# A four-byte tile of an eight-core layer-stack and attention kernel is declared last instead of in the middle

## The diff under test

The declaration of `fed` moves from between `scal` and `fold` to the end of the SBUF tiles. No instruction, wait, semaphore or transfer is added, removed or reordered. The tiles declared between the two places start lower by the room that `fed` took: among them the split weights `win_h`, `win_l`, `wo_h`, `wo_l`, the split activations `uh_all` and `ul_all`, and attention's `xt`, `nt`, `e_own`, `qm`, `kt`, `th`, `h`, `hb`, `o` and `qt`. The tiles declared before it keep their place: `x_res`, `xh`, `xl`, `u_all`, `gate_all`, `yh`, `yl`, `emb`, the raw weights that DMAs fill, `wb_hl`, `wc_h`, `wc_hl` and `zn`.

```diff
@@ -109,7 +109,6 @@
         bias = sb("bias", [P, D])
         planes, protos = sb("planes", [P, P]), sb("protos", [P, S])
         scal = sb("scal", [P, 8])
-        fed = sb("fed", [P, 1])
         fold, qmask = sb("fold", [P, W]), sb("qmask", [P, 2])
         spread, pick, count_ones = sb("spread", [P, W, R]), sb("pick", [P, HC, S]), sb("count_ones", [P, 2, W])
         awo = wo_raw[:, 0:KC]
@@ -159,6 +158,7 @@
         et = [sb("et_own", [P, HQ, HC, T])[:], x_res[:].rearrange("p k t -> p (k t)").rearrange("p (j c t) -> p j c t", j=HQ, c=HC)]
         h, hb = [sb(f"h{i}", [P, D]) for i in range(3)], [sb(f"hb{i}", [P, D]) for i in range(3)]
         o = [sb(f"o{i}", [P, KC, T]) for i in range(2)]
+        fed = sb("fed", [P, 1])
 
 
         banks = [ps(f"bank{i}", [P, 512]) for i in range(8)]
```

## The computation

```python
def _layer(x, W_in_l, cw, cb, WB, WC, Dv, Wo, g, b):      # 4 layers
    xp = x @ W_in_l.T                                     # 256 -> 2 * 512
    x_in, x_gate = jnp.split(xp, 2, axis=-1)
    xc = <depthwise causal convolution of x_in, 4 taps> + cb
    u = _silu(xc)
    Bu = u @ WB.T                                         # 512 -> 64
    hs = <scan over time: h = 0.95 * h + 0.05 * bu>
    y = (hs @ WC.T + Dv * u) * _silu(x_gate)
    z = y @ Wo.T + x
    return <layer norm of z> * g + b
h = _layer over the 4 layers, from tok_emb[tokens] + pos_emb
h = h + attention(_layernorm(h))     # 16 heads, keys and values pooled into 128 soft buckets, then softmax
h = h + ffn(_layernorm(h))           # fp8-rounded input, 256 -> 256
```

## Where the time went without the edit

| | |
|---|---|
| time before, median of 3 runs | 335.18 us (335.01 to 336.39) |
| the profiled execution | 335.99 us; its span on the slowest core 334.1 us |
| spans of the 8 cores | 330.8 to 334.1 us |
| PE busy | 307.7 us, 92% of the span |
| VectorE (DVE) busy | 294.9 us, 88% |
| ScalarE (ACT) busy | 232.1 us, 69% |
| GpSimd (POOL) busy | 221.9 us, 66% |
| chain that ended last, by engine | PE 68%, DVE 13%, issue 11%, DMA 3%, ACT 3%, POOL 1% |
| VectorE's memset of `fed` | 0.059 us, at 0.8 us |
| ScalarE's Silu on `fed` | 0.205 us, at 2.0 us |

### One profiled run, no edit

The page is one execution under the profiler, slowest core; times in us unless marked ns, Lnnn a source line. Parts: engine busy times, 40 slices in busy tenths (PEclk is TensorE's granted clock), DMA queues, the critical chain, the costliest instruction groups (busy, mean ns, idle before and its releaser), DMA issues.

```text
span 334.1 us, 9821 instructions; the slowest of 8 cores (330.8 to 334.1 us)
## 1 busy us (share of the span) xinstructions
PE 307.7 (92%) x3756; PEld 285.1 (85%) x3756; DVE 294.9 (88%) x691; ACT 232.1 (69%) x462; POOL 221.9 (66%) x202
## 2 busy tenths in 40 slices
PE   5689999999999999999999899999999998897954
PEld 5579999999999999999999789778777885696842
DVE  2487998999999999999999988799878999999793
ACT  2489997788878978987897955885746475461721
POOL 6677799898877879886888988767530642551230
PEclk9689999999999999999999999999999999999995
DMA  5876520310221011001000000000000000000011
GB/s 76 164 188 136 140 61 3 114 61 4 63 81 32 2 63 65 12 24 33 31 2 1 2 0 2 3 2 4 2 2 4 2 22 2 16 22 2 4 41 39
DMA packets 8382, 12.75 MB, mean 38 GB/s; under 512 B 1552, under 2 KB 4752, under 8 KB 8336
## 3 DMA queue, kind: packets, MB, share of 16 engines
q1 hardware_dynamic: 7952, 11.08, 13.3%
q0 software_dynamic: 384, 1.05, 1.3%
HBM read 11.07 MB, written 1.05 MB: 36 GB/s over the span
## 4 chain that ended last, share of the span: by engine, by line
PE 68%; DVE 13%; issue 11%; DMA 3%; ACT 3%; POOL 1%; POOLq 0%; DVEq 0%; ACTq 0%
PE bank L1238 30%; PE bank L1299 13%; PE bank L1254 4%; DMA emb<-in_tok_emb,idx 2%; PE bank L1270 2%; PE bank L1272 2%; PE bank L1287 2%; PE bank L1440 2%; PE bank L1322 2%; PE bank L1458 2%; PE bank L1474 2%; PE bank L1489 1%; DVE nmx L1064 1%; DVE u_all L963 1%; DVE lmax L1039 1%
## 5 line engine op out<-in xcount | busy, mean ns | idle before, releaser
L963 DVE SCALAR_TENSOR_TENSOR u_all<-bank,par,u_all 128x254 f32<-128x254 f32 (+2 forms) x192 | 77.5, 464 | 2.6 <-ACT u_all L626 2.3
L1238 PE MATMUL bank<-xh,win_h 128*128 128x256 f32 x288 | 60.9, 293 | 3.0 <-DVE u_all L963 1.5
L1238 PE MATMUL bank<-xh,win_l 128*128 128x256 f32 x288 | 58.3, 284 | 0.0
L1238 PE MATMUL bank<-xl,win_h 128*128 128x256 f32 x288 | 58.2, 284 | 0.0
L1238 PEld LDWEIGHTS bank<-xh,win_h 128*128 128x128 f32 x288 | 45.0, 193 | 4.8 <-issue 3.2
L429 POOL TENSOR_TENSOR ul_all<-u_all,uh_all 128x512 fp32r<-128x512 f32 x32 | 41.3, 1294 | 6.8 <-ACT u_all L645 6.7
L1238 PEld LDWEIGHTS bank<-xh,win_l 128*128 128x128 f32 x288 | 45.1, 192 | 0.0
L1238 PEld LDWEIGHTS bank<-xl,win_h 128*128 128x128 f32 x288 | 45.0, 192 | 0.0
L435 POOL TENSOR_TENSOR yl<-u_all,yh 128x512 fp32r<-128x512 f32 x32 | 41.1, 1294 | 2.2 <-ACT yh L568 2.1
L1299 PE MATMUL bank<-wo_h,yl 128*128 128x256 f32 x128 | 36.2, 282 | 0.0
L1299 PE MATMUL bank<-wo_l,yh 128*128 128x256 f32 x128 | 36.2, 282 | 0.0
(11 more groups left out here) (185 smaller groups left out, 853.8 us busy)
## 6 DMA issues: line engine op xcount, KB each, us to landing
win_raw<-in_win SPq DMA_DIRECT2D x7, 512.0 KB, 5.4
wo_raw<-in_wo SPq DMA_DIRECT2D x4, 512.0 KB, 4.3
wc_raw<-in_wc SPq DMA_DIRECT2D x8, 128.0 KB, 2.9
out<-zn SPq DMA_DIRECT2D x8, 128.0 KB, 1.7
win_raw<-in_win SPq DMA_DIRECT2D x2, 256.0 KB, 7.0
wb_raw<-in_wb SPq DMA_DIRECT2D x4, 128.0 KB, 4.5
win_raw<-in_wqk SPq DMA_DIRECT2D x1, 512.0 KB, 3.9
win_raw<-in_wv SPq DMA_DIRECT2D x1, 256.0 KB, 3.2
```

The lines of the kernel that those rows point to most:

```text
L963: nc.vector.scalar_tensor_tensor(dst[:, :, n:T], src[:, :, 0:T - n], par[:, k_par, 4 * m + 3 - n:4 * m + 4 - n], dst[:, :, n:T], ALU.mult, ...
L1238: last = nc.tensor.matmul(outp, l(k), r(k), start=(n == 0), stop=(n == 3 * chunks - 1))
```

## Measured

Run time went down by 0.95%.

The changed kernel took 332.46 us (331.98 to 334.14, 7 runs) where the kernel before took 335.49 us (335.01 to 336.83, 7 runs). The ratio is 0.9905, with a 95% interval of 0.9882 to 0.9927: it is faster by 0.95%. The profiled execution took 334.14 us and its span on the slowest core was 332.3 us.

What follows compares the result with a forecast made beforehand. The prediction took the steps to be bound by the pace of TensorE's matmuls, with moved and unmoved operands alike. Its terms summed to 0 to -0.2 us, giving 335.1 us, with a range of 333.4 to 336.4 us.

Steps and rivals of the forecast that it cites:

- What bounds the steps: Steps between 50 and 150 us: TensorE busy 100.00 of 100 us at clock 1.00, so bound by its matmuls' pace.
- That nothing but addresses changes: Whole kernel: no instruction added, removed or moved; only tiles behind `fed` get lower addresses, by four bytes or their real room.
- The step that failed: Steps' matmuls: moved and unmoved operands differ by at most 2 ns, at 0.118 to 0.12 us each; unmoved ones not faster.
- The sum: Whole kernel: 0 to -0.2 us, at 335.1 us; GpSimd's twelve times 13 ns is 0.16 us, mostly beside the path.
- The strongest way to the other side: Steps: old offset costs 1280 matmuls 2 ns each, 2.6 us, giving 332.6 us; faster by over 0.5% had chance 0.13.
- Slower: Whole kernel: slower by over 0.5%, needing new conflicts between engines at the new addresses, which no row shows; chance 0.08.

## Afterwards

### Why the prediction was wrong: the operands were judged one by one

The main cause: without the 32 bytes that the four-byte tile took in the middle of SBUF (109888 to 109920 of each partition), the starts of the two operands of the large matmuls of the steps stood 64 bytes apart modulo 256 and no longer 96, and three blocks of matmuls of each step ran at 113.5 to 117.9 ns a matmul and no longer at 118.3 to 120.0. One of the two is a tile that moved (the split weights `win` and `wo`, the split activations `uh_all` and `ul_all`), the other one that stayed. By the median paces, from start to start, in each step the 24 input matmuls behind the output projection went from 118.3 to 113.8 ns each (108 ns), eight into the state from 118.8 to 113.5 ns (42 ns), 24 of the output projection from 120.0 to 117.9 ns (50 ns): 0.20 us, 3.2 us over 16 steps. Measured on the stretch of the steps it was 181.72 - 178.87 = 2.85 us of a gain of 3.0 us. The medians put it somewhat high, because the input block of 24 gains less in the last steps (from about 121 to about 119 ns). That the gain went with the distance, and not with the moved operand's address, is shown by a pair of runs: with the moved operands at a multiple of 256 and the rest unmoved the kernel took 335.4 us; with them at the same multiple of 256, but the other operands 64 bytes higher as well, it took 332.7 us. Nor did it go with a start of one operand of any kind at 64 modulo 128: in the second of these runs the products out of the state had both operands there, 0 bytes apart, and stayed at 120.0 ns.

- **What bounds the steps** was read rightly. TensorE is busy 100.00 of 100 us between 50 and 150 us before and after, with a granted clock of 1.00 in both, and the faster matmuls shortened the time: 848 of them in that stretch became 864, and the steps' stretch lost 2.85 us.
- **That nothing but addresses changes** was right. The order of instructions is the same on every engine.
- **The step that failed: "moved and unmoved operands differ by at most 2 ns, and the unmoved ones are not the faster", hence nothing to gain.** It compared tiles one at a time, as if each had a cost of its own. In the runs the pace went with the pair: with the moved operands at a multiple of 256, the input block ran at 118.5 ns with the other operands at 128 modulo 256 and at 113.8 ns with them at 192. The products out of the state, which served as the untouched standard at 120 ns, have both operands at 128 modulo 256, distance 0, and that was itself one of the slower cases: with their states moved 64 bytes away they ran at 117.9 ns, and in 28 of 96 steps at 113.5. All four paces of the kernel before lay at 118 ns or above, and none near 113 ns was there to be compared with. Four figures between 118 and 120 ns looked like one floor.
- **The sum**, 0 to -0.2 us, rested on that step. The only cost that it held, 13 ns on a GpSimd operation with a moved tile, did not react: the operation on the moved `e_own` took 1071 ns before and 1071 after. The 32 bytes made no difference to it.
- **The strongest way to the other side** was put at 332.6 us, close to the 332.46 measured, but by 2 ns on each of 80 matmuls of a step. Measured were 4.5 and 5.3 ns on 32 of them, 2.1 ns on 24, and about 0 on the other 24 input matmuls, which run in two blocks of twelve. The near agreement of the totals is in part chance. It was given too little weight (13% for faster), and the range of 333.4 to 336.4 us ended above it.
- **Slower** was held to need new conflicts between engines, which no run shows. What the runs show is that another distance slowed single blocks: with the tile last and 96 bytes at its old place (distance 160), the input matmuls did go to 120.0 ns, but the output projection went to 117.4 ns, and the ratio of the times, 1.002, with an interval of 0.9997 to 1.0042, shows no slowdown.

What stays open: why the pace goes with the distance. The runs show addresses and paces, and no single read or write of SBUF. That TensorE's own two reads get in each other's way would be a guess. What the traces say is that the other engines' work shifts from step to step and the pace doesn't. In the kernel before, all 88 blocks of 24 input matmuls between 50 and 175 us on the eight cores ran at 118.3 ns a matmul, while GpSimd was busy for 61 to 91% of the block and ScalarE for 54 to 76%. Two of them, one step apart (PE, PEld, DVE, ACT, POOL busy us and instructions; granted clock; DMA share; GB/s):

```profile
52.53:55.37 2.84, 2.84 (x27) 2.84 (x25) 2.67 (x9) 1.54 (x3) 2.58 (x3) 1.00 0.00 0
63.89:66.73 2.84, 2.84 (x27) 2.84 (x25) 2.57 (x9) 1.65 (x4) 1.75 (x2) 1.00 0.04 11
```

GpSimd is busy 2.58 us in one and 1.75 us in the other, and both take 2.84 us. No run separated the reads or writes of other engines at the same offsets from TensorE's own.

Open too is what selects between two rhythms at the same distance. After the change, between 45 and 175 us, every gap between starts in the block of 24 input matmuls, from its fourth matmul on, is 113 or 114 ns; the first block of twelve, with the same tiles at the same distance, stays at 118.0 ns. With 96 unused bytes in front of the weights in the kernel before (distance 192), whole blocks of 24 run at gaps of 113 and 114 ns or of 117 to 119 ns, and change over from step to step. What ran before a block may have a part in it, which no run separated: with only the states set 64 bytes apart from their weights in the kernel after, the output projection went to 113.3 ns and the input block to 118.0 ns in 28 of 96 steps, at unchanged distances of their own.

### What to carry to other kernels

In the steps of this kernel, where TensorE was busy 100.00 of 100 us at a granted clock of 1.00, the placement of its operands was worth up to 0.95%: with 32 bytes per partition less between the activations and the weights, and no change in any instruction, the kernel took 332.46 us and not 335.49, and with 96 unused bytes more in front of the weights 333.11 us, 0.6% less than before. So in a kernel like this one the placement is worth a run of its own. Read the pace from start to start of back-to-back matmuls of one shape, and compare pairs of addresses and not single tiles; where all paces are alike, that does not show that they are at the floor: here four lay between 118.3 and 120.0 ns, and one of them went to 113.8. And count what a small tile takes in the allocation, here 32 bytes for four, before judging a declaration that moves.

### What the runs showed of the hardware

The same 128x128 by 256-column fp32r matmul ran at several steady paces, from 113.3 to 120.0 ns, at the same granted clock of 1.00 (50 to 150 us, every run), and which one it ran at went in part with the distance of its two operands in SBUF. With the large tiles' distance at 0, 32 and 96 modulo 128 the three blocks ran at 117.4 to 120.0 ns, and at 64 modulo 128 at 113.4 to 118.0 ns (medians; distance as the start of the moved operand less that of the other):

| run | distance modulo 256 | input, 24 | into the state | output projection | steps' stretch |
|---|---|---|---|---|---|
| kernel before | 96 | 118.3 ns | 118.8 ns | 120.0 ns | 181.72 us |
| tile kept, with 64 bytes | 128 | 118.5 | 118.6 | 119.2 | 181.62 |
| tile last, gap of 96 bytes | 160 | 120.0 | 118.4 | 117.4 | 181.80 |
| kernel after | 64 | 113.8 | 113.5 | 117.9 | 178.87 |
| kernel after, all 64 bytes higher | 64 | 113.8 | 113.5 | 117.9 | 178.92 |
| gap in front of the split weights | 192 | 113.4 and 117.6 in turn | 117.6 to 118.0 | 114.1 and 118.0 in turn | 179.26 |

Between 45 and 175 us each of the four products was seen near two paces at 64 modulo 128, 113.3 to 114.2 and 117.5 to 118.2 ns (a few blocks mix them), the one out of the state with its states set 64 bytes apart. At the other distances none of them had a median under 117.4 ns. So in these runs the fast pace, 113.3 to 114.2 ns, came only at a distance of 64 modulo 128, and not always there.

The shift of the change left the other engines' operations as they were: the costliest VectorE group took 464 ns a piece before and 466 after, ScalarE's writes of the moved `uh_all` 629 and 626, and GpSimd's of the moved `ul_all` 1294 and 1294.
